# Centring and weighting of the embedded tokens: one VectorE instruction with two operations in place of two GpSimd instructions

## Chip, cores and metric

The kernel runs on one Trainium2 chip, on 8 cores. The 64 images are shared out, 8 to a core; every core runs the same program on its own images with its own copy of the weights, and the cores exchange nothing. The metric is the device time in microseconds of the slowest core. Engines are called as in the profile: PE (TensorE), DVE (VectorE), ACT (ScalarE), POOL (GpSimd), SP (SyncE, which here issues all DMAs).

## What is computed

Each image passes through an embedding with a float attention, a fixed-point attention and a mixture of 8 experts. The change touches the normalisation between the embedding and the float attention:

```python
tokens = jnp.einsum('npi,di->npd', patches, W_map) + b_map
tokens = jnp.concatenate([cls, tokens], axis=1) + positional_embeddings(SEQ, HIDDEN_D)[None]
mean = jnp.mean(tokens, axis=(-2, -1), keepdims=True)     # one mean for a whole image
var = jnp.var(tokens, axis=(-2, -1), keepdims=True)
x = (tokens - mean) / jnp.sqrt(var + LN_EPS) * ln_w + ln_b # ln_w, ln_b: one value per token and channel
```

The heads' q, k and v are made from x, and the attention's output is added to the tokens. After that come a fixed-point attention (12 heads, integers of 16 bits), and a router that picks 2 of 8 experts for every row.

## The kernel before

An image has 198 rows of 192 channels; they lie as two tiles of 99 partitions, so most steps of an image work on [99, 2, 192], which the profile prints as 99x384. Rows of the images are gathered into units of 256 for the router and the experts.

The work of an image is cut into some 145 steps with names of a stage: load (patches), embed, soft (float attention), qkv and fixed (fixed-point attention), move (DMAs through a scratch tensor in HBM, `heads_scratch`), and for a unit route and experts. `step_table` (from line 73) lists each step with the engine that runs it, its cost in ns, the steps that it comes after, and the PSUM bank that it fills; `either` rows may go to one of several engines (`load.low`, for one, to POOL at 1300 ns or to DVE at 770 ns; `soft.H`, `qkv.low` and `route.low` likewise). `Plan` then makes the order before anything runs: a list scheduler which goes through all steps of all 8 images once, keeps a clock for every engine, and always places the step that can start first, among those of its engine that can start within `WINDOW` (100 ns) the one of lowest rank. A rank is made of the image's number, minus the length of the chain behind the step, plus a constant of the stage (`BACK`) and one of the step (`EXTRA`: -15662.14 for `embed.xc`, 1412.0 for `embed.xw`). Of an `either` step it takes the engine on which it would end first. It knows of no contention between engines. Each engine's program is its list in that order: the engine works strictly in order, and waits on semaphores for what the others make. Where the plan sees PE idle, `kept_streaming` (L1239) puts in matmuls of ones that nobody reads.

The steps around the change, for image i:

- `embed.ptok0/1` (PE, L1015 to L1017): the patches' matmuls, with patches split into a high and a low part (`load.high`, L643, on ACT or DVE; `load.low`, L646, tile XT_low, on POOL or DVE).
- `embed.tok` (DVE, L1428), `embed.psum` (PE), `embed.negmean` (DVE, L1434): tokens with their sum, then minus the mean, one value in each partition.
- `embed.sq` (ACT, L1274), `embed.psq` (PE), `embed.var` (DVE, L1439), `embed.rstd` (POOL, L1721, tile rstdA): the variance and its inverse root.
- beside that chain: `embed.xc` (POOL, L1729), xn = tok - mean, and `embed.xw` (POOL, L1734), xn = xn * lnw in place. There is one buffer xn: `embed.xc` of image i waits for `embed.xn` of image i-1.
- `embed.xn` (DVE, L1450): xp = xn * rstd + lnb, after both chains. PE turns xp (L1003), and the float attention follows.

Other DVE steps that the prediction names: `soft.n2` (L1483, tile nms), `qkv.x2a` (L1537, four TENSOR_SCALAR instructions) and `route.x3` (L1590, the same for a unit), `fixed.H2` (L1573). `move.qk` writes `heads_scratch` after DVE made `parts`, and `move.heads` reads it back with 16 DMAs (SP, L949).

Of the kernel before, what the change touches and what calls it, by code (L numbers as in the profile page):

```python
# [12 lines left out]
ALU = mybir.AluOpType  # L13
# [4 lines left out]
W = 192  # L18
# [3 lines left out]
T = ROWS // 2  # L22
# [22 lines left out]
D_XT, D_TOK, D_STACK, D_V, D_H, D_H2, D_ROWS, D_XTC, D_ACC, D_HM, D_PARTS, D_HIGH = 2, 3, 2, 2, 3, 2, 3, 2, 2, 2, 4, 2  # L45
# [30 lines left out]
def step_table(images):  # L76
# [7 lines left out]
    def add(name, engine, ns, after="", fills=None, emptied_by=None):  # L84
        s.append((name, {engine: ns}, fills, emptied_by, after.split()))
# [15 lines left out]
    add("embed.psq", "PE", 370, "embed.sq", "G", "embed.var")  # L101
    add("embed.var", "DVE", 180, "embed.psq")
    add("embed.rstd", "POOL", 560, "embed.var")
    add("embed.xc", "POOL", 830, "embed.negmean embed.xn-1")
    add("embed.xw", "POOL", 1010, "embed.xc")
    add("embed.xn", "DVE", 640, "embed.rstd embed.xw embed.pxT0-1 embed.pxT1-1")
    add("embed.pxT0", "PE", 340, "embed.xn", "G", "embed.xT0")
    either("embed.xT0", {"ACT": 500, "DVE": 580}, "embed.pxT0 soft.pqk0-1 soft.pqk1-1 embed.pv-1")
# [320 lines left out]
def tower(nc, x, pos, base, ln_w, ln_b, wmap, w_a, w_b, b_b, w_p, b_p, w_r, b_r, w_e, b_e, cls, eye, out):  # L429
    images = x.shape[0]  # L430
    ctx = ExitStack()
    with ctx:
# [18 lines left out]
        lnw = sb("lnw", [T, 2, W])  # L451
# [14 lines left out]
        tok = sb("tok", [T, D_TOK, 2, W])  # L466
        rowsum = sb("rowsum", [T, D_TOK, 1])
        negmean = sb("negmean", [T, D_TOK, 1])
# [4 lines left out]
        xn = sb("xn", [T, 2, W])  # L473
# [111 lines left out]
        def done(step, image=0):  # L585

            return made_by(step, image), plan.count(step, image)
# [813 lines left out]
        def _(dve):  # L1401
            v = nc.vector
# [34 lines left out]
            def variance_kept(i):  # L1437
                dve.wait_ge(*done("embed.psq", i))
                v.tensor_scalar(varA[:, i % D_TOK], bank("embed.psq", i)[0:T, 0:1], 1.0 / NTOK, EPS, ALU.mult, ALU.add)\  # L1439
                    .then_inc(dve_done["embed"], 1)  # L1440

            def tokens_normed(i):
                dve.wait_ge(*done("embed.rstd", i))
                dve.wait_ge(*done("embed.xw", i))
                if i:

                    for k in (0, 1):
                        dve.wait_ge(*done(f"embed.pxT{k}", i - 1))
                in_heads = [rows.rearrange("p t (h e) -> p t h e", h=HEADS) for rows in (xn[:], lnb[:])]
                v.scalar_tensor_tensor(xp[:, :, :, 0:DH], in_heads[0], rstdA[:, i % D_TOK], in_heads[1], ALU.mult, ALU.add)\  # L1450
                    .then_inc(dve_done["embed"], 1)
# [236 lines left out]
            for rows in vB:  # L1688
                v.memset(rows[:], 0.0).then_inc(values_padded, 1)
            first_need = {"embed.xn": [(consts_made, FIRST_CONSTS)], "soft.q0": [done("setup.low_rows")], "soft.n2_0": [(consts_made, CONSTS)]}  # L1690
            run = {**Either(dve, "DVE").steps(), "embed.tok": tokens_kept, "embed.negmean": mean_kept,
                   "embed.var": variance_kept, "embed.xn": tokens_normed, "soft.q": lambda i, g: float_part(i, g, 0),
                   "soft.k": lambda i, g: float_part(i, g, 1), "soft.mx": row_maxima, "soft.rden": sums_inverted, "soft.hm": heads_divided,
                   "qkv.bn": qkv_stats, "qkv.mv": lambda i: row_moments("qkv", i, bnB, mvB),
                   "qkv.var": lambda i: row_variance("qkv", i, mvB, varB), "qkv.scale": qkv_scale,
# [16 lines left out]
        def _(pool):  # L1712
# [7 lines left out]
                d = i % D_TOK  # L1720
                q.tensor_tensor(rstdA[:, d], varA[:, d], halfneg[0:T, 0:1], ALU.pow).then_inc(pool_done["embed"], 1)  # L1721

            def tokens_centred(i):
                pool.wait_ge(*done("embed.negmean", i))
                if i:

                    pool.wait_ge(*done("embed.xn", i - 1))
                d = i % D_TOK
                q.tensor_tensor(xn[:], tok[:, d], negmean[:, d].unsqueeze(2).to_broadcast([T, 2, W]), ALU.add)\  # L1729
                    .then_inc(pool_done["embed"], 1)  # L1730

            def tokens_weighted(i):
                pool.wait_ge(*done("embed.xc", i))
                q.tensor_tensor(xn[:], xn[:], lnw[:], ALU.mult).then_inc(pool_done["embed"], 1)  # L1734

            def qkv_rstd(i):
                pool.wait_ge(*done("qkv.var", i))
                q.tensor_tensor(rstdB[:], varB[:], halfneg[0:T], ALU.pow).then_inc(pool_done["qkv"], 1)
# [22 lines left out]
            for made, rows in enumerate(bias_ones, len(fills)):  # L1761
                q.tensor_copy(rows, ones[BIAS, 0:1].to_broadcast([B_LOW + 1 - B_HIGH, rows.shape[1]]))\
                    .then_inc(consts_made, 1)
                pool.wait_ge(consts_made, made + 1)
            first_need = {"embed.xw": [(addends_loaded, 16 * ADDENDS)]}
            run = {**Either(pool, "POOL").steps(), "embed.rstd": embed_rstd, "embed.xc": tokens_centred,
                   "embed.xw": tokens_weighted, "qkv.rstd": qkv_rstd, "route.rstd": route_rstd,
                   "setup.place": placing}
            run_steps("POOL", run, first_need)


def numbered(step):
# [88 lines left out]
```

## Time and profile before

| | us |
|---|---|
| median of 3 runs | 334.76 |
| lowest and highest run | 333.59, 342.57 |
| the profiled execution, its own time | 337.82 |
| its span, slowest core (core 1) | 336.0 |
| spans of the 8 cores | 326.7 to 336.0 |

The profile is one execution, shown on its slowest core, core 1. A row of a timeline gives the start from the span's beginning and the length; "x4" are four instructions merged. Rows of groups give the busy time of all, the mean of one, and the idle time of the engine ahead of them with what ended it. Busy time of an instruction includes time in which it stood on its engine and got no data.

### The profile page before, as it was taken

What the parts mean: (1) busy time and instruction counts of PE and PEld (TensorE: products, weight loads), DVE (VectorE), ACT (ScalarE), POOL (GpSimd) and SP (SyncE); (2) the same over time, 40 slices, a digit from 0 to 9 for tenths busy, and PEclk for the clock granted to TensorE, in tenths of its full rate; (3) what the DMA queues carried; (4) which work ended last, traced back from release to release, by engine and by line L of the source; (5) the groups of instructions that cost most, each with busy time, mean ns of one, the idle gap of its engine ahead of it and who ended that gap; (6) DMA issues with size and microseconds to landing.
All of it is one profiled execution on the core that took longest, in us unless ns stands there. A gap on an engine that the chain in (4) does not pass through costs nothing.

```text
span 336.0 us, 8863 instructions; the slowest of 8 cores (326.7 to 336.0 us)
## 1 busy us (share of the span) xinstructions
PE 309.8 (92%) x3090; PEld 255.5 (76%) x3090; DVE 262.9 (78%) x719; ACT 211.0 (63%) x405; POOL 75.6 (22%) x122
## 2 busy tenths in 40 slices
PE   8988897799998989987999999998999999999896
PEld 8987676577876867875778678776687779888895
DVE  4369879865877686979669989779997996876786
ACT  4269585863877868877476798877977553540110
POOL 7526218532023011315011121000011311001110
PEclk9999997956997999999599999999999999999799
DMA  7947102110145222320131001224003223200000
GB/s 178 294 130 238 40 2 72 38 36 2 36 66 118 39 38 50 49 53 0 38 65 29 2 3 39 58 71 73 28 14 75 45 77 61 55 26 21 23 0 30
DMA packets 28902, 19.43 MB, mean 58 GB/s; under 512 B 21659, under 2 KB 25847, under 8 KB 28859
## 3 DMA queue, kind: packets, MB, share of 16 engines
q1 hardware_dynamic: 28859, 18.87, 23.6%
q8 instruction: 26, 0.43, 0.5%
q14 instruction: 17, 0.14, 0.1%
HBM read 13.99 MB, written 3.65 MB: 53 GB/s over the span
## 4 chain that ended last, share of the span: by engine, by line
PE 50%; DVE 17%; DMA 9%; SPq 9%; issue 7%; ACT 5%; POOL 1%; DVEq 0%; ACTq 0%; POOLq 0%
SPq L949 8%; PE G L1177 6%; PE G L1239 6%; DMA heads_scratch<-parts 6%; PE G L1003 5%; DVE nm L1477 4%; PE S L1077 4%; PE G L1206 3%; PE G L1053 3%; PE S L1155 2%; PE G L1057 2%; PE G L1055 2%; PE G L1056 2%; PE G L1054 2%; PE S L1166 2%
## 5 line engine op out<-in xcount | busy, mean ns | idle before, releaser
L1477 DVE TENSOR_REDUCE nm<-S 99x4 f32<-99x788 f32 x48 | 46.1, 970 | 9.3 <-PE S L1132 9.1
L1310 ACT ACTIVATE PA<-S 99x792 f32<-99x792 f32 x48 | 39.1, 831 | 8.9 <-PE S L1155 8.1
L1265 ACT ACTIVATE S<-S 99x792 int16<-99x792 f32 x48 | 38.6, 829 | 9.4 <-PE S L1166 9.0
L1680 DVE SCALAR_TENSOR_TENSOR acc<-G,gate,acc 128x192 f32<-128x192 f32 x91 | 37.4, 414 | 5.4 <-PE G L1057 3.3
L1464 DVE SCALAR_TENSOR_TENSOR stA<-hiA,Wa,S 128x396 fp32r<-128x396 f32 x48 | 29.2, 620 | 5.2 <-ACT hiA L1265 4.5
L1239 PE MATMUL G<-ones 99*99 99x99 f32 x278 | 30.7, 268 | 1.1 <-POOL ones L1759 1.1
L1239 PEld LDWEIGHTS G<-ones 99*99 99x99 f32 x278 | 29.4, 183 | 1.7 <-POOL ones L1759 1.1
L1015 PE MATMUL G<-W_map_high,XT_high 128*99 128x192 f32 x96 | 25.9, 270 | 0.5 <-ACT xTR L643 0.5
L646 POOL TENSOR_TENSOR XT_low<-XT,XT_high 128x588 fp32r<-128x588 f32 x11 | 15.8, 1433 | 44.1 <-ACT XT_high L643 32.2
L1017 PE MATMUL G<-W_map_high,XT_low 128*99 128x192 f32 x96 | 24.8, 258 | 0.0
L1016 PE MATMUL G<-W_map_low,XT_high 128*99 128x192 f32 x96 | 24.8, 258 | 0.0
L1177 PE MATMUL G<-SB,vB 99*32 99x198 f32 x384 | 22.3, 344 | 1.8 <-DVE SB L643 0.8
L1177 PE MATMUL G<-PA,vA 99*32 99x198 f32 x384 | 22.9, 353 | 0.5 <-ACT PA L1310 0.3
L1077 PE MATMUL S<-xTA,Wa 64*128 64x198 f32 x192 | 22.7, 362 | 0.7 <-DVE nm L1477 0.4
L1132 PE MATMUL S<-stA 64*99 64x198 f32 x192 | 18.9, 288 | 3.1 <-DVE stA L1464 2.8
L1265 ACT ACTIVATE hiA<-S 128x792 fp32r<-128x792 f32 x24 | 19.6, 829 | 3.4 <-PE S L1077 3.3
L1155 PE MATMUL S<-stA 64*99 64x198 f32 x192 | 19.8, 290 | 2.0 <-ACT stA L643 0.7
L643 ACT ACTIVATE stA<-G 2x396 fp32r<-2x396 f32 x37 | 18.2, 493 | 5.4 <-PE G L1003 4.1
L1053 PE MATMUL G<-We_high,xTC_high 128*128 128x384 f32 (+1 forms) x52 | 21.3, 410 | 0.2 <-DVE acc L1680 0.2
L1206 PE MATMUL G<-Wp,zB 128*99 128x192 f32 x96 | 18.9, 351 | 1.5 <-DVE zB L1555 1.5
L1166 PE MATMUL S<-stB 64*99 64x198 bf16 x192 | 16.5, 261 | 3.5 <-DMA stB<-heads_scratch 2.4
L1155 PEld LDWEIGHTS S<-stA 64*99 64x99 f32 x192 | 12.5, 165 | 9.1 <-issue 3.3
(194 smaller groups left out, 802.4 us busy)
## 6 DMA issues: line engine op xcount, KB each, us to landing
stB<-heads_scratch SPq DMA_DIRECT2D x128, 37.1 KB, 2.0
XT<-x_dram SPq DMA_DIRECT2D x16, 294.0 KB, 3.8
heads_scratch<-parts SPq DMA_DIRECT2D x8, 297.0 KB, 4.0
SB<-w_e_dram SPq DMA_DIRECT2D x1, 1536.0 KB
out_dram<-acc SPq DMA_DIRECT2D x6, 192.0 KB, 2.0
PA<-wmap_dram SPq DMA_DIRECT2D x2, 288.0 KB, 4.4
PA<-w_b_dram SPq DMA_DIRECT2D x1, 576.0 KB
rows<-H SPq DMA_DIRECT2D x4, 74.2 KB
```

What stands on the lines that cost most here:

```text
L949: sp.dma_start(stB[first:first + DH, d, :, s, :], heads[b]).then_inc(heads_spread[d], 16)
L1053: mm(dst, x_high[:, 0, rows], w_high[:, 0, columns], start=True, stop=False)
L1077: last = mm(b[:, pair, s * ROWS:(s + 1) * ROWS], Wqk[rows, g, s, :], xTA[rows, g, :], start=True, stop=True)
L1155: last = mm(s[0:T, h, t * ROWS:(t + 1) * ROWS], stA[rows, g, 1, pair, tile_rows(t)], stA[rows, g, 0, pair, :], start=True, stop=True)
L1177: last = mm(b[32 * j:32 * j + 32, 0:n], v[:, t, 4 * g + j, :], weights[0:T, pair, j % 2, t, :], start=(t == 0), stop=(t == 1))
L1206: last = mm(b[0:T, t * W:(t + 1) * W], zB[:, g, tile_rows(t)], Wp[:, g, :], start=(g == 0), stop=(g == GROUPS - 1))
L1239: mm(spare, ones[:], ones[:], start=True, stop=True)
L1265: return nc.scalar.activation(dst, src, ACT.Copy, scale=scale)
L1310: nc.scalar.activation(PA[0:T, (PAIRS * i + p) % D_PARTS].rearrange("p h c r -> p h (c r)"), bank(f"soft.psc{p}", i)[0:T, :, 0:2 * ROWS], ...
L1464: v.scalar_tensor_tensor(stA[:, g, s], hiA[:, (GROUPS * i + g) % D_HIGH, :, columns], low_rows[:, s:s + 1], bank(f"soft.pqk{g}", i)[:, :, ...
L1477: v.tensor_reduce(nm[:, (GROUPS * i + g) % 2, pair], scores[:, :, :, 1:], AX.X, ALU.max, negate=True)\
L1680: v.scalar_tensor_tensor(acc[:, d, t, :], bank(f"experts.pe{u}", i)[:, o + e * W:o + (e + 1) * W], gate[:, i % D_XTC, t, 2 * q + e:2 * q + ...
```

## The change

Step `embed.xc` is gone. `embed.xw` becomes one DVE scalar_tensor_tensor, xn = (tok + negmean) * lnw, with a cost of 640 ns in the table, after `embed.negmean` and `embed.xn` of the image before. POOL keeps `embed.rstd`. `BACK` and `EXTRA` stay as they are, so the DVE step has the constant 1412.0. The plan is made anew from the changed table.

```diff
--- before.py
+++ after.py
@@ -101,8 +101,7 @@
     add("embed.psq", "PE", 370, "embed.sq", "G", "embed.var")
     add("embed.var", "DVE", 180, "embed.psq")
     add("embed.rstd", "POOL", 560, "embed.var")
-    add("embed.xc", "POOL", 830, "embed.negmean embed.xn-1")
-    add("embed.xw", "POOL", 1010, "embed.xc")
+    add("embed.xw", "DVE", 640, "embed.negmean embed.xn-1")
     add("embed.xn", "DVE", 640, "embed.rstd embed.xw embed.pxT0-1 embed.pxT1-1")
     add("embed.pxT0", "PE", 340, "embed.xn", "G", "embed.xT0")
     either("embed.xT0", {"ACT": 500, "DVE": 580}, "embed.pxT0 soft.pqk0-1 soft.pqk1-1 embed.pv-1")
@@ -1439,6 +1438,16 @@
                 v.tensor_scalar(varA[:, i % D_TOK], bank("embed.psq", i)[0:T, 0:1], 1.0 / NTOK, EPS, ALU.mult, ALU.add)\
                     .then_inc(dve_done["embed"], 1)
 
+            def tokens_weighted(i):
+                dve.wait_ge(*done("embed.negmean", i))
+                if i:
+
+                    dve.wait_ge(*done("embed.xn", i - 1))
+                else:
+                    dve.wait_ge(addends_loaded, 16 * ADDENDS)
+                d = i % D_TOK
+                v.scalar_tensor_tensor(xn[:], tok[:, d], negmean[:, d], lnw[:], ALU.add, ALU.mult).then_inc(dve_done["embed"], 1)
+
             def tokens_normed(i):
                 dve.wait_ge(*done("embed.rstd", i))
                 dve.wait_ge(*done("embed.xw", i))
@@ -1689,7 +1698,7 @@
                 v.memset(rows[:], 0.0).then_inc(values_padded, 1)
             first_need = {"embed.xn": [(consts_made, FIRST_CONSTS)], "soft.q0": [done("setup.low_rows")], "soft.n2_0": [(consts_made, CONSTS)]}
             run = {**Either(dve, "DVE").steps(), "embed.tok": tokens_kept, "embed.negmean": mean_kept,
-                   "embed.var": variance_kept, "embed.xn": tokens_normed, "soft.q": lambda i, g: float_part(i, g, 0),
+                   "embed.var": variance_kept, "embed.xw": tokens_weighted, "embed.xn": tokens_normed, "soft.q": lambda i, g: float_part(i, g, 0),
                    "soft.k": lambda i, g: float_part(i, g, 1), "soft.mx": row_maxima, "soft.rden": sums_inverted, "soft.hm": heads_divided,
                    "qkv.bn": qkv_stats, "qkv.mv": lambda i: row_moments("qkv", i, bnB, mvB),
                    "qkv.var": lambda i: row_variance("qkv", i, mvB, varB), "qkv.scale": qkv_scale,
@@ -1720,19 +1729,6 @@
                 d = i % D_TOK
                 q.tensor_tensor(rstdA[:, d], varA[:, d], halfneg[0:T, 0:1], ALU.pow).then_inc(pool_done["embed"], 1)
 
-            def tokens_centred(i):
-                pool.wait_ge(*done("embed.negmean", i))
-                if i:
-
-                    pool.wait_ge(*done("embed.xn", i - 1))
-                d = i % D_TOK
-                q.tensor_tensor(xn[:], tok[:, d], negmean[:, d].unsqueeze(2).to_broadcast([T, 2, W]), ALU.add)\
-                    .then_inc(pool_done["embed"], 1)
-
-            def tokens_weighted(i):
-                pool.wait_ge(*done("embed.xc", i))
-                q.tensor_tensor(xn[:], xn[:], lnw[:], ALU.mult).then_inc(pool_done["embed"], 1)
-
             def qkv_rstd(i):
                 pool.wait_ge(*done("qkv.var", i))
                 q.tensor_tensor(rstdB[:], varB[:], halfneg[0:T], ALU.pow).then_inc(pool_done["qkv"], 1)
@@ -1762,11 +1758,9 @@
                 q.tensor_copy(rows, ones[BIAS, 0:1].to_broadcast([B_LOW + 1 - B_HIGH, rows.shape[1]]))\
                     .then_inc(consts_made, 1)
                 pool.wait_ge(consts_made, made + 1)
-            first_need = {"embed.xw": [(addends_loaded, 16 * ADDENDS)]}
-            run = {**Either(pool, "POOL").steps(), "embed.rstd": embed_rstd, "embed.xc": tokens_centred,
-                   "embed.xw": tokens_weighted, "qkv.rstd": qkv_rstd, "route.rstd": route_rstd,
+            run = {**Either(pool, "POOL").steps(), "embed.rstd": embed_rstd, "qkv.rstd": qkv_rstd, "route.rstd": route_rstd,
                    "setup.place": placing}
-            run_steps("POOL", run, first_need)
+            run_steps("POOL", run, {})
 
 
 def numbered(step):
```

## Rows read from the trace of the kernel before

**Rows 1.** Page, part 1: busy us, share of the span, instructions by engine.

```profile
PE 309.8 (92%) x3090; PEld 255.5 (76%) x3090; DVE 262.9 (78%) x719; ACT 211.0 (63%) x405; POOL 75.6 (22%) x122
```

**Rows 2.** Page, part 4: the chain that ended last, by engine.

```profile
PE 50%; DVE 17%; DMA 9%; SPq 9%; issue 7%; ACT 5%; POOL 1%; DVEq 0%; ACTq 0%; POOLq 0%
```

**Rows 3.** The cores: span and mean granted TensorE clock.

```profile
core 0: 328.8 us, clock 0.974
...
core 1: 336.0 us, clock 0.954
```

**Rows 4.** Windows, core 1: PE, PEld, DVE, ACT, POOL busy, then PEclk, DMA, GB/s.

```profile
56.00:70.00 14.00, 11.57 (x117) 8.47 (x118) 13.12 (x28) 10.62 (x22) 6.81 (x7) 0.87 0.08 23
...
70.00:84.00 14.00, 14.00 (x99) 11.48 (x99) 7.30 (x16) 6.36 (x14) 4.59 (x6) 0.60 0.09 23
...
98.00:112.00 14.00, 12.05 (x125) 9.64 (x126) 9.52 (x29) 10.72 (x20) 3.92 (x6) 0.88 0.47 89
...
196.00:210.00 14.00, 13.80 (x153) 11.06 (x153) 12.77 (x37) 12.27 (x25) 3.63 (x5) 1.00 0.10 24
```

**Rows 5.** Groups by form, POOL: xcount | busy us, mean ns | idle before, releaser.

```profile
L1734 POOL TENSOR_TENSOR xn<-xn,lnw 99x384 f32<-99x384 f32 x8 | 10.2, 1277 | 0.7
...
L1729 POOL TENSOR_TENSOR xn<-tok,negmean 99x384 f32<-99x384 f32 x8 | 7.5, 941 | 25.7 <-DVE negmean L1434 25.7
```

**Rows 6.** Groups by form, DVE, columns as in rows 5.

```profile
L1450 DVE SCALAR_TENSOR_TENSOR xp<-xn,rstdA,lnb 99x384 f32<-99x384 f32 x8 | 5.9, 732 | 1.0 <-POOL rstdA L1721 1.0
...
L1483 DVE TENSOR_TENSOR nms<-nm,nms 99x8 fp32r<-99x8 f32 x24 | 5.8, 242 | 1.9 <-ACT nms L643 1.8
...
L1573 DVE SCALAR_TENSOR_TENSOR H<-o,H 99x384 f32<-99x384 int32 x8 | 4.4, 555 | 0.1
```

**Rows 7.** Timeline around image 0: start us, us, engine, operation, [idle before <-releaser].

```profile
16.13 1.00 POOL L1734 TENSOR_TENSOR xn<-xn,lnw 99x384 f32<-99x384 f32 x1
...
16.70 0.16 DVE L1439 TENSOR_SCALAR varA<-G 99x1 f32<-99x1 f32 x1 [1.62 <-PE G L1068]
...
17.09 0.57 POOL L1721 TENSOR_TENSOR rstdA<-varA,halfneg 99x1 f32<-99x1 f32 x1
...
17.63 1.29 POOL L646 TENSOR_TENSOR XT_low<-XT,XT_high 128x588 fp32r<-128x588 f32 x1
...
17.76 1.57 DVE L1450 SCALAR_TENSOR_TENSOR xp<-xn,rstdA,lnb 99x384 f32<-99x384 f32 x1 [0.22 <-POOL rstdA L1721]
```

**Rows 8.** Timeline around image 1.

```profile
30.47 1.27 POOL L1729 TENSOR_TENSOR xn<-tok,negmean 99x384 f32<-99x384 f32 x1 [0.24 <-DVE negmean L1434]
...
30.97 0.79 DVE L1483 TENSOR_TENSOR nms<-nm,nms 99x8 fp32r<-99x8 f32 x1
```

**Rows 9.** Timeline around image 3, and one undisturbed group of L1537 (last row).

```profile
62.91 3.44 DVE L1537 TENSOR_SCALAR x<-H,mvB,scaleB 99x192 f32<-99x192 f32 x4
...
63.10 1.35 POOL L646 TENSOR_TENSOR XT_low<-XT,XT_high 128x588 fp32r<-128x588 f32 x1 [1.18 <-ACT XT_high L643]
...
64.40 0.83 POOL L1729 TENSOR_TENSOR xn<-tok,negmean 99x384 f32<-99x384 f32 x1
...
65.31 0.99 POOL L1734 TENSOR_TENSOR xn<-xn,lnw 99x384 f32<-99x384 f32 x1
...
90.30 1.12 DVE L1537 TENSOR_SCALAR x<-H,mvB,scaleB 99x192 f32<-99x192 f32 x4
```

**Rows 10.** Timeline around image 6.

```profile
154.26 1.31 POOL L1729 TENSOR_TENSOR xn<-tok,negmean 99x384 f32<-99x384 f32 x1
...
154.70 2.51 DVE L1590 TENSOR_SCALAR x<-rows,mvC,rstdC 128x192 f32<-128x192 f32 x4
```

**Rows 11.** The chain in order of time: start us, us, what.

```profile
63.20 3.15 DVE x L1537 x3
...
86.55 5.78 DMA heads_scratch<-parts
...
156.62 0.59 DVE x L1590 x2
```

## The prediction

> **What bounds the kernel now.** I read the busy times first. PE is busy for 92% of the span, DVE for 78%, POOL for 22% [rows 1]. Read by itself that says: PE is the limit, POOL is idle, so taking work from POOL and giving it to DVE moves it the wrong way. The chain of waits corrects it: PE holds 50% of it, DVE 17%, the DMAs and their issue 18%, ACT 5%, POOL 1% [rows 2]. So no engine is the limit alone; work is handed between engines in fixed order, and DVE's time reaches the end at about one microsecond in six, POOL's hardly at all. The windows show where DVE has room: it is busy 13.12 of 14 us from 56 to 70 and 12.77 from 196 to 210, but 7.30 from 70 to 84 and 9.52 from 98 to 112 [rows 4]. Last the cores: all run the same program, yet core 0 takes 328.8 us at a mean clock of 0.974 and core 1 336.0 at 0.954 [rows 3]. The clock of 2.4 GHz falls to 1.2 for stretches, the time of a core follows, and the slowest core is the metric.
>
> **What is removed.** Sixteen POOL instructions, 10.2 and 7.5 us, 17.7 in all [rows 5]. Does anything wait for them? The second one has no idle time of note ahead of it, the first waits for negmean; behind them `embed.xn` waits for rstdA and for nothing else that the profile shows (1.0 us of idle in all, put down to rstdA [rows 6]). So xn was nearly always there first: the two are hidden behind squares, sum and root. Only in image 0 does POOL's order cost something: varA was written at 16.86 (16.70 + 0.16), rstdA started at 17.09, as the weighting ended at 17.13 [rows 7]. That is 0.27 us.
>
> But they cost on another engine, and this is what a share of busy time hides. The four instructions of L1537 take 1.12 us as a group where POOL is still, and 3.44 in image 3, where POOL runs XT_low, then the centring, then the weighting beside them [rows 9]. With the two gone XT_low still holds them until 64.45; one of the four is done by then, the other three need three quarters of 1.12, 0.84 us, so the group ends at about 65.3 instead of 66.35: 1.05 us back. In image 6 the like group of L1590 takes 2.51 beside the centring [rows 10]; against 1.12 that is 1.39. In image 1 an nms of mean 0.24 takes 0.79 and ends as the centring ends [rows 6, 8]: 0.55. Together 3.0 us of DVE's 262.9 are waiting for these POOL instructions.
>
> The Trainium skill has the rule behind it ("SBUF — State Buffer", Who interferes with whom): DVE and GpSimd share a pair of ports, taken for a whole instruction, and the loser blocks fully; it counts among DVE's takers the tensor_scalar forms in a two-port mode and every instruction with two SBUF inputs against a GpSimd instruction that reads SBUF. The groups above agree, with 3.44 against 1.12 us. The same rule speaks against the change, as the new instruction reads two tensors of SBUF and can be held by XT_low; were it held each time, the sum would be that of the slower rival below.
>
> **What is added.** Eight DVE instructions with two SBUF inputs on 99x384. The nearest rows are H<-o,H, same tile and two SBUF inputs, 0.555 us, and xp<-xn, mean 0.732 with one of 1.57 among the eight, so 0.62 for the other seven [rows 6, 7]. I take 0.56: 8 x 0.56 = 4.5 us of DVE. The other end is 1.57, the xp that ran beside XT_low. DVE's busy time should thus rise by only 4.5 - 3.0 = 1.5, to about 264, and POOL's fall to 75.6 - 17.7 = 58.
>
> What of it lies on the path, image by image, if the order stayed as it is:
> - Image 0: DVE idles 1.62 us before varA [rows 7], the new step fits in; gain 0.27.
> - Image 1: 0.56 added, 0.55 given back by nms: 0.
> - Image 2, in the dense window 56 to 70: between 0 and 0.56, I take 0.3.
> - Image 3: xp is due only in the window from 70 to 84, half empty, so the step is covered, and L1537 stands in the chain for 3.15 us [rows 4, 11]: gain 1.05.
> - Images 4 and 5: covered (4.5 us free in the window 98 to 112; for 5 I take the same): 0, at most 0.56 each.
> - Image 6: of the 1.39 only what is in the chain can count, and the chain has 0.59 of L1590 [rows 11]: gain 0.6.
> - Image 7, dense window from 196: 0.3, at most 0.56.
>
> Sum: -0.27 - 1.05 - 0.6 + 0.3 + 0.3 = -1.3 us. The ends: -3.3 if all relief (3.0 + 0.27) comes through and all new steps are covered, +4.5 if none comes and none is covered.
>
> **The order.** It doesn't stay. The plan sees 555 ns more on DVE eight times, sees POOL free, and knows nothing of the ports: in its account the change is a loss of 4.5 us on DVE and the relief isn't there. From image 0 on each step is placed by clocks that have moved by half a microsecond, against windows of 100 ns, so positions on all engines, the engine of an `either` step, the banks and the number of fillers change, while ranks stay. `embed.xw` has a constant 17 us later than `embed.xc` had, but it is still ranked ahead of `embed.xn` (constant 23199), so it should not be what xp waits for. The chance that the new order's waits fall better is there, but the bigger pieces that an order must hide can only be hidden or laid bare. I price that by two rows. One is a transfer of parts to `heads_scratch` without cover, 5.78 us [rows 11]. The other is the clock: core 1 lost 336.0 x 0.046 = 15.5 us of clock, core 0 328.8 x 0.026 = 8.5; seven more, with the same order, and a span 7.2 us longer [rows 3]. A step placed otherwise opens gaps on PE elsewhere, and after the looser stretch from 56 the clock is at 0.60 from 70 to 84 [rows 4]. I take one such loss, the middle of 5.8 and 7.2, 6.5 us, as the cost of the new order; 0 and 13 (both) are its ends.
>
> Forecast: 337.8 - 1.3 + 6.5 = 343.0 on the profiled execution's own scale. That execution lay 3.1 above the median of the runs (337.82 to 334.76), so 339.9 us, 1.5% slower. A measurement of this kernel can tell about 2% from no change, that is below 328.1 and above 341.5.
>
> **The rivals.**
> - *The order costs nothing*: only the direct sum, 334.76 - 1.3 = 333.5 us. For it: POOL is 1% of the chain and fillers take up some of PE's time, so there is slack to absorb shifts. Against: the kernel's span already varies by 9 us between cores with equal order.
> - *DVE becomes what ends last.* The new step stands in DVE's strict order; whatever follows it (maxima, stA, xp) waits while it is held by an XT_low on POOL, and POOL, emptied, is given more `load.low`, `qkv.low` and `soft.H` steps by the plan, each a new collision. Price: 8 x 1.57 = 12.6 us, no relief reaching the end, less 0.27: +12.3, so 347 us. It decides from the point where a POOL step beside the new one is the rule, over four of eight: four held and four not are 8.5, which is 343.0, over the bound. For it: image 0 shows such a hold, and the windows of images 2 and 7 have no room. Against: xp, of the same form, was held once in eight.
> - *Relief and a kinder order*: the whole 3.3 us comes back, and the slowest core has core 0's clock, 7.2 us less than core 1's in this execution: 337.8 - 10.5 = 327.3. On the scale of the median that can't be had in full, since the lowest run is 333.6; I set 328. For it: core 0 shows it is possible. Against: it needs two gains.
>
> **How the numbers follow.** The forecast's case 0.42, no cost of order 0.21, DVE last 0.27, relief with a kinder order 0.10. The likeliest is 339.9, whose own range, the order term from 3 to 10, is 336 to 343; it spreads 0.28 within 2% and 0.14 above. The second gives 0.19 within and 0.02 faster, the third 0.23 slower and 0.04 within, the fourth 0.07 faster and 0.03 within. So faster 0.09, within 2% 0.54, slower 0.37. The range takes in the second case and most of the third and leaves out the tails: 330 to 348.
>
> **What would show it.** In the profile of the changed kernel: POOL near 58 us and without L1729 and L1734; eight DVE instructions xn<-tok,negmean,lnw of 0.55 to 0.62 us, longer only beside POOL; DVE at 263 to 266; L1537 and L1590 groups at 1.1 us except beside XT_low; rstdA of image 0 starting right after varA. The order term shows as longer waits of PE and DVE for one another or for the scratch DMAs, at places that have no link with xn, and as more or fewer stretches at the low clock. It is wrong if DVE's busy time rises by 4 us or more (no relief), if the new instruction takes over 0.7 us (its price), if xp waits for it (its rank), or if the span falls although DVE's waits grow.

## The result and the profile after

The changed kernel takes 356.62 us (median; the forecast said 339.9, range 330 to 348), before 334.9 on the same chips. The ratio is 1.067, 95% interval 1.060 to 1.073: 21.7 us slower where the forecast had 5.1, and outside its range. In some executions the cores of a die, or the whole program, run slower at a lower clock; ratios, intervals and mean spans leave these out where nothing else is said, and two profiles shown below (the later nms, and the gap filled) are of such executions.

Page, part 1 of the profile after, taken on core 0, to be read against [rows 1]:

```profile
PE 328.9 (93%) x3154; PEld 271.1 (77%) x3154; DVE 264.9 (75%) x728; ACT 208.1 (59%) x401; POOL 60.5 (17%) x109
```

POOL fell from 75.6 to 60.5 us and DVE rose from 262.9 to 264.9. Those are nearly the 58 and 264 of the forecast. By its groups POOL runs fewer XT_low in the new order (9 instead of 11) and more of the H steps (5 instead of 2). So the engines do the work that was expected of them, and the span is still 18 us longer. PE's busy time rose by 19; 5 of it are fillers (30.7 us in 278 before, 35.9 in 324 after, by their groups), the rest is the same work. A busy time that grows with equal work is the first sign of a slower clock. The chain of waits (part 4 of the page) fits that, against [rows 2]: DVE's share went down and PE's up.

```profile
PE 57%; DVE 12%; DMA 8%; SPq 8%; issue 7%; ACT 6%; POOL 1%; DVEq 0%; ACTq 0%; POOLq 0%
```

Of the view of the cores the slowest and the fastest (mean granted clock behind the span):

```profile
core 0: 354.0 us, clock 0.904
...
core 4: 341.1 us, clock 0.945
```

All eight lie at 0.904 to 0.945; before, the eight were at 0.953 to 0.990 ([rows 3] show two of them). The four windows of [rows 4], now of core 0 (PE, PEld, DVE, ACT, POOL busy; then the granted clock in the third column from the end):

```profile
56.00:70.00 14.00, 12.32 (x92) 9.55 (x91) 12.26 (x30) 10.66 (x22) 5.95 (x5) 0.66 0.16 44
70.00:84.00 14.00, 13.31 (x91) 9.69 (x92) 6.67 (x15) 6.80 (x13) 0.00 (x0) 0.50 0.00 1
98.00:112.00 14.00, 12.91 (x129) 10.94 (x126) 11.13 (x23) 10.72 (x21) 2.95 (x3) 0.88 0.60 84
196.00:210.00 14.00, 13.76 (x168) 10.01 (x165) 10.81 (x31) 12.85 (x26) 0.00 (x0) 1.00 0.13 25
```

From 70 to 84 PE runs at half clock throughout, and is busy for 13.31 of 14 us with 91 matmuls; POOL has nothing at all to do. DVE and ACT, with 6.7 and 6.8 us, wait for PE.

The instruction itself, in the groups by form and in the view of its tile (minimum, median, maximum in ns), against [rows 5, 6]:

```profile
L1449 DVE SCALAR_TENSOR_TENSOR xn<-tok,negmean,lnw 99x384 f32<-99x384 f32 x8 | 4.9, 614 | 0.2
...
L1459 DVE SCALAR_TENSOR_TENSOR xp<-xn,rstdA,lnb 99x384 f32<-99x384 f32 x8 | 6.0, 751 | 0.1
```

```profile
L1449 DVE SCALAR_TENSOR_TENSOR xn<-tok,negmean,lnw x8: 601/617/620, 15.2 to 204.0; 99x384 f32<-99x384 f32 x8
```

It takes 0.614 us, not 0.56: the nearer of the two rows was xp<-xn without its held one, 0.62. And it is never held; all eight lie between 601 and 620 ns. xp is as before, one of eight held. Around image 0, against [rows 7]:

```profile
15.17 0.62 DVE L1449 SCALAR_TENSOR_TENSOR xn<-tok,negmean,lnw 99x384 f32<-99x384 f32 x1
...
16.76 0.16 DVE L1438 TENSOR_SCALAR varA<-G 99x1 f32<-99x1 f32 x1 [0.96 <-PE G L1067]
...
17.00 0.57 POOL L1730 TENSOR_TENSOR rstdA<-varA,halfneg 99x1 f32<-99x1 f32 x1 [2.52 <-DVE varA L1438]
...
17.66 1.72 DVE L1459 SCALAR_TENSOR_TENSOR xp<-xn,rstdA,lnb 99x384 f32<-99x384 f32 x1
```

The new step stands in what was an idle gap of DVE (0.96 us of it are left ahead of varA). rstdA starts 0.24 us behind the start of varA, where before it was 0.39 (17.09 - 16.70).

### The profile page after: what moved, and what is told of

Same layout as the page of the kernel before. It is cut to its first block, busy times and chain, and to the rows that moved or that the text cites. A ratio compares the mean times of both kernels' runs of the same rounds, so it can differ in the third digit from the quotient of the medians.

```text
span 354.0 us, 8983 instructions; the slowest of 8 cores (341.1 to 354.0 us)
## 1 busy us (share of the span) xinstructions
PE 328.9 (93%) x3154; PEld 271.1 (77%) x3154; DVE 264.9 (75%) x728; ACT 208.1 (59%) x401; POOL 60.5 (17%) x109
## 4 chain that ended last, share of the span: by engine, by line
PE 57%; DVE 12%; DMA 8%; SPq 8%; issue 7%; ACT 6%; POOL 1%; DVEq 0%; ACTq 0%; POOLq 0%
PE G L1176 9%; SPq L948 7%; PE G L1002 7%; PE G L1238 6%; DMA heads_scratch<-parts 4%; PE G L1205 3%; PE S L1154 3%; DMA rows<-H 3%; DVE nm L1486 3%; PE S L1076 3%; PE G L1052 3%; PE S L1165 3%; PE S L1131 2%; DVE acc L1689 2%; PE G L1054 2%
## 5 line engine op out<-in xcount | busy, mean ns | idle before, releaser
L1238 PE MATMUL G<-ones 99*99 99x99 f32 x324 | 35.9, 268 | 2.5 <-POOL ones L1755 1.1
L1238 PEld LDWEIGHTS G<-ones 99*99 99x99 f32 x324 | 33.5, 181 | 4.1 <-POOL ones L1755 1.1
L1176 PE MATMUL G<-SB,vB 99*32 99x198 f32 x384 | 24.5, 372 | 2.6 <-DVE SB L642 1.8
L1176 PE MATMUL G<-PA,vA 99*32 99x198 f32 x384 | 26.3, 395 | 0.1
L1154 PE MATMUL S<-stA 64*99 64x198 f32 x192 | 21.1, 314 | 4.7 <-ACT PA L1309 2.5
L642 DVE CAST SB<-S 99x792 f32<-99x792 int16 x32 | 18.1, 567 | 8.7 <-ACT S L1264 8.5
L1154 PEld LDWEIGHTS S<-stA 64*99 64x99 f32 x192 | 13.9, 188 | 11.5 <-issue 3.7
L642 ACT ACTIVATE stA<-G 2x396 fp32r<-2x396 f32 x39 | 19.2, 493 | 5.2 <-PE G L1002 3.7
L1165 PE MATMUL S<-stB 64*99 64x198 bf16 x192 | 17.9, 282 | 3.9 <-DMA stB<-heads_scratch 3.4
L1131 PE MATMUL S<-stA 64*99 64x198 f32 x192 | 19.8, 302 | 0.7 <-ACT PA L1309 0.7
L1076 PEld LDWEIGHTS S<-xTA,Wa 64*128 64x128 f32 x192 | 16.8, 201 | 4.1 <-issue 3.3
```

Source lines behind the costliest of these rows:

```text
L642: return nc.scalar.activation(dst, src, ACT.Copy) if self.key == "ACT" else nc.vector.tensor_copy(dst, src)
L1076: last = mm(b[:, pair, s * ROWS:(s + 1) * ROWS], Wqk[rows, g, s, :], xTA[rows, g, :], start=True, stop=True)
L1154: last = mm(s[0:T, h, t * ROWS:(t + 1) * ROWS], stA[rows, g, 1, pair, tile_rows(t)], stA[rows, g, 0, pair, :], start=True, stop=True)
L1165: last = mm(s[0:T, h, t * ROWS:(t + 1) * ROWS], st[:, 1, tile_rows(t)], st[:, 0, :], start=True, stop=True)
L1176: last = mm(b[32 * j:32 * j + 32, 0:n], v[:, t, 4 * g + j, :], weights[0:T, pair, j % 2, t, :], start=(t == 0), stop=(t == 1))
L1238: mm(spare, ones[:], ones[:], start=True, stop=True)
```

## The experiments

Times vary between chips and sessions, so each kernel was measured beside the kernel before, and the ratio is what counts. "Lost clock" below is worked out for a core and an execution as its span times (1 - its mean granted clock): the time that a core at 354.0 us and 0.904 has lost is 34.0 us.

**The order kept, the instruction changed.** The plan is made from the table of before; then its lists are edited.

```diff
+        for i in range(images):
+            self.order["POOL"].remove(("embed.xc", i))
+            self.order["POOL"].remove(("embed.xw", i))
+            at = self.order["DVE"].index(("embed.negmean", i)) + 1
...
+            self.order["DVE"].insert(at, ("embed.xw", i))
```

> The instruction alone: the plan is made from the table of before, then both POOL steps are taken out of its lists and the new DVE step is put right behind embed.negmean of the same image. All other positions, banks and fillers are those of before. Theory A (the new order costs the time, the instruction nearly nothing): the direct sum of the prediction, -1.3 us, so 331 to 337 us, ratio 0.99 to 1.005, DVE busy about 264 us, L1537-like groups at 1.1 us except beside XT_low, mean clocks of the cores 0.95 to 0.98. Rival B (the instruction on DVE costs it): 350 us or more, as in the changed kernel.

Ratio 0.986 (0.971 to 1.001), 335.84 us beside 340.5. The instruction costs nothing that this measurement can see; whether it gains anything stays open, as the interval reaches 1. Its page, part 1, and two of its groups by form:

```profile
PE 305.5 (93%) x3090; PEld 252.0 (76%) x3090; DVE 263.4 (80%) x727; ACT 210.4 (64%) x405; POOL 58.6 (18%) x106
```

```profile
L1553 DVE TENSOR_SCALAR x<-H,mvB,scaleB 99x64 f32<-99x64 f32 x16 | 4.9, 308 | 0.0
...
L1499 DVE TENSOR_TENSOR nms<-nm,nms 99x8 fp32r<-99x8 f32 x24 | 4.8, 201 | 1.6 <-ACT nms L649 1.5
```

DVE's total is 263.4: 4.9 us were added for xn, and it rose by 0.5. So 4.4 us that other DVE instructions had spent standing behind POOL are back: nms from a mean of 242 to 201 ns [rows 6] over 24, the short ones of the L1553 group (L1537 before) from 417 to 308, while the long ones went from 410 to 436. Of the two groups that the prediction priced, the one of image 3 takes 2.09 us instead of 3.44 (1.35 back, 1.05 forecast), and the one of image 6, now at 152 us, 1.11 instead of 2.51 (1.40 back, 1.39 forecast). Relief and added work nearly cancel. The group of image 3, timeline, against [rows 9]:

```profile
63.97 2.09 DVE L1553 TENSOR_SCALAR x<-H,mvB,scaleB 99x192 f32<-99x192 f32 x4
```

**The new order, the instructions of before.** The changed kernel's plan, with the two POOL steps put back in place of the DVE one.

```diff
+        for i in range(images):
+            self.order["DVE"].remove(("embed.xw", i))
...
+            pool[at:at] = [("embed.xc", i), ("embed.xw", i)]
```

> The order alone: the plan of the changed kernel, with the two POOL instructions of before in place of the DVE one; they are put into POOL's list where its plan reaches the end of embed.negmean. Theory A: 352 to 360 us, ratio 1.05 to 1.08, mean clocks 0.90 to 0.95. Rival B: 334 to 342 us. If both parts share the loss, 343 to 350.

360.34 us beside 340.5, medians of all executions. No ratio with an interval was formed; the two comparable executions of this kernel (359.4 and 361.29) and the three of before (336.73 to 337.87) have means that stand 1.068 apart, as the changed kernel's 1.067. The order alone makes all of the loss.

**No step changed, another order.** One number in the planner's table, by 20 ns. Steps and their code are those of before; the plan changes their order, the engine of some `either` steps (eight fewer on ACT and eight more on DVE in the first of the two) and the planned fillers (106 before, then 126 and 123).

```diff
-    add("embed.sq", "ACT", 1170, "embed.negmean embed.sq-1")
+    add("embed.sq", "ACT", 1190, "embed.negmean embed.sq-1")
```

> No instruction is changed: only the cost of embed.sq in the planner's table is 1190 instead of 1170 ns, and the plan is made anew with the same constants. Theory A (any new order under the old constants can lose like this): 345 to 362 us, clocks lower than before's 0.95 to 0.99. Rival B, or a rival that ties the loss to the place of the centring: within 1% of before, 332 to 338.

Ratio 1.085 (1.069 to 1.101).

```diff
-        add(f"soft.hm{g}", "DVE", 300, f"soft.rden{g} soft.H-{D_HM}")
+        add(f"soft.hm{g}", "DVE", 280, f"soft.rden{g} soft.H-{D_HM}")
```

> As the last one, by another entry: the cost of soft.hm is 280 instead of 300 ns in the table, nothing else. By the planner's own clocks this order is the shorter one of the two. Theory A: 340 to 352 us, between before and the last one. Rival: within 1% of before.

Ratio 1.032 (1.010 to 1.054). Two kernels with the very steps of before lose 3 and 8.5% by a step of 20 ns in a price. The change's 6.7% lies between them, and no run here shows a part of it that belongs to the centring.

The planner itself had said something of this. Its plan has a length, the end of the last step by its own clocks (`Plan.time` of each kernel), which is known before anything runs. Beside it the mean span over all cores of the comparable executions:

| | plan, us | mean span, us |
|---|---|---|
| before | 309.5 | 329.7 |
| soft.hm by 20 ns | 315.8 | 339.8 |
| changed kernel | 318.2 | 348.8 |
| embed.sq by 20 ns | 322.4 | 357.7 |

So a change that adds 4.4 us of DVE in the planner's account (8 x 0.555) came out as a plan 8.7 us longer, and the four spans lie in the order of the plans. The spans grow by 1.6 to 2.2 times what the plans do; the planner knows neither ports nor the clock.

**Where the order's time goes.** Over all cores and executions that were compared, the mean span and the mean lost clock are (output of a small calculation on the spans and clocks of the runs; the last columns are a straight line through the cores, span against lost clock):

```
                                    cores  span   lost   line
before                                176  329.7   9.0   321.8 + 0.88 x lost
order kept, instruction changed        16  326.3   4.1   323.0 + 0.81 x lost
changed kernel                         32  348.8  25.9   326.0 + 0.88 x lost
new order, instructions of before      16  351.3  28.3   327.7 + 0.83 x lost
```

Cores with the same program differ, and they differ by 0.8 to 0.9 us for each microsecond of lost clock. Before and after stand 19.1 us apart: (25.9 - 9.0) x 0.88 = 14.9 of that goes with the clock, and 326.0 - 321.8 = 4.2 is left for the new order's waits at equal clock. Where the two meet in lost clock, at 15 to 20 us, the cores of before take 335.3 (six of them) and those of the changed kernel 340.5 (six). The split is an estimate: the lines are drawn out to a clock that no core of the changed kernel had, and the plan, which has no clock in it, grew by 8.7. So the waits are some 4 to 9 us and what goes with the clock some 10 to 15. This is a reading of runs, not yet a cause: a gap on PE may lower the clock, or both may come from something else. The next runs go at that.

**More fillers, and none.** FILLER and KEPT_FREE decide how many matmuls of ones stand in PE's expected gaps.

```diff
-    FILLER, KEPT_FREE, FILLED = 170.0, 100.0, 1.0
+    FILLER, KEPT_FREE, FILLED = 110.0, 0.0, 1.0
```

> The changed kernel in its own order, with more filler matmuls on PE (the planner's FILLER 110 for 170 ns and KEPT_FREE 0 for 100, some 280 for 130 after the first group); nothing else moves. Theory A2 (most of what the new order loses it loses as granted clock): mean clocks rise from 0.90 to 0.95 towards 0.96 to 0.98 and the time falls by 8 to 15 us, to 340 to 348. Rival (the new order loses by its waits, the clock only follows them, and fillers can't mend it): clocks may rise, the time stays within 3 us of 356.6 or goes up.

Ratio 1.105 (1.084 to 1.125). The plan has 259 fillers now in place of 138. The clocks of the profiled execution rose only to 0.929 to 0.950, and the time went up by some 15 us; the fillers stand in PE's way. The expectation was wrong: the clock can't be bought everywhere at this price.

> Control: the kept order with the DVE step, and the same rule for more fillers. Its clocks are 0.97 to 0.995 already. Theory A2: nothing to gain, within 1% of the kept order's ratio of 0.986, so 0.98 to 0.995. Rival (fillers stand in PE's way): 1.00 to 1.02.

Ratio 1.024 (0.995 to 1.052), with clocks of 0.975 to 0.994. The interval is wide, but the mean span went from 326.3 to 339.6 us at nearly the same lost clock (4.1 and 4.8): the control says the same, the cost is the fillers' own.

```diff
-    FILLER, KEPT_FREE, FILLED = 170.0, 100.0, 1.0
+    FILLER, KEPT_FREE, FILLED = 170.0, 1e6, 1.0
```

> The kept order with the DVE step and without the planned fillers; only the first group of 40 stays. Theory A2: gaps on PE now bring the clock down, mean clocks 0.90 to 0.94, and the time rises by 10 to 20 us, ratio 1.02 to 1.05. Rival (the clock follows the order and not the activity of PE): clocks stay at 0.97 or above, ratio 0.98 to 0.99.

Ratio 1.004 (0.997 to 1.012). The clocks fell to 0.926 to 0.955, less far than expected, and the time rose by 2% over the order kept and not by 3 to 6. Lost clock went from 4.1 to 21.4 us and the mean span only from 326.3 to 332.7. What the fillers win in clock they partly cost in time. That a low clock costs little where PE has little to do would fit this; no run here shows it stretch by stretch.

> The changed kernel in its own order without the planned fillers, the counterpart of the kept order without them: both then run at a low clock, so what is left between them is the order's own waits. Theory A2 (clock is most of the loss): ratio to before 1.02 to 1.05, within 4 us of where the changed kernel would be with the clock of before, so 340 to 350. Rival (the waits of the new order are the loss, at any clock): 355 us or more, ratio 1.06 or more, as far above the kept order without fillers (1.004) as the changed kernel is above the kept order (1.067 to 0.986).

Ratio 1.058 (1.036 to 1.081), between the two expectations. The new order loses 35.1 us of clock even here, 14 more than the kept order without fillers. So fillers don't decide between the orders; the new one loses clock in both forms. And lost clock isn't a price by itself: against the changed kernel with its fillers this one lost 9 us more of clock, and its mean span was 345.9 instead of 348.8. The slopes of 0.8 to 0.9 hold among the cores of one program, not from one program to another.

**One gap, in and out.** These look at a single place. In the kernel before, L1537 stands 3.44 us behind POOL [rows 9], the nms behind it is late, and PE waits. The view of waits of core 0, 62 to 70 us, before and then with the order kept:

```profile
PE G L1003 <- DVE nms L1483: 1.7, 1, 1.7
```

```profile
PE G L1009 <- DVE nms L1499: 1.0, 1, 1.0
```

Same order, same place: 1.7 us of waiting became 1.0 (1.7 on all eight cores before, 0.8 to 1.0 on the eight of the order kept). The windows from 70 to 73 us, four cores of before and four of the order kept (mean clock in the third column from the end, matmuls in brackets behind PE busy):

```profile
70.00:73.00 3.00, 3.00 (x21) 2.88 (x18) 1.81 (x6) 1.75 (x6) 1.27 (x1) 0.50 0.14 23
...
70.00:73.00 3.00, 3.00 (x22) 2.56 (x18) 1.71 (x5) 2.04 (x6) 1.37 (x1) 0.50 0.01 2
...
70.00:73.00 3.00, 3.00 (x33) 2.64 (x33) 1.94 (x6) 2.71 (x8) 1.20 (x1) 0.91 0.22 47
...
70.00:73.00 3.00, 3.00 (x38) 2.33 (x30) 1.97 (x6) 2.29 (x7) 1.36 (x1) 0.93 0.12 15
```

```profile
70.00:73.00 3.00, 2.91 (x43) 2.52 (x41) 2.80 (x8) 2.15 (x7) 2.09 (x3) 1.00 0.22 58
...
70.00:73.00 3.00, 3.00 (x21) 2.86 (x18) 1.54 (x6) 1.77 (x6) 1.01 (x1) 0.50 0.28 83
...
70.00:73.00 3.00, 2.92 (x38) 2.60 (x41) 2.96 (x7) 2.49 (x7) 2.05 (x3) 1.00 0.15 27
...
70.00:73.00 3.00, 2.88 (x40) 2.31 (x39) 2.60 (x7) 1.94 (x6) 2.09 (x4) 1.00 0.31 85
```

Before, the clock is down here on all eight cores, on six of them at 0.50 or 0.55; with the order kept on one of eight (the second row). A core runs 32 to 43 matmuls in these 3 us at the full clock and 20 to 22 at the half (over the eight cores of either). So a gap that is 0.7 us shorter goes with a full clock behind it. How much of the order kept's better time that explains, the next run tells.

Putting the gap back, with nothing held by POOL:

```diff
+        k = next(k for k in dve[dve.index(("qkv.x2a", 0)):] if k[0].startswith("soft.n2"))
+        dve.remove(k)
+        dve.insert(dve.index(("qkv.x2", 0)) + 1, k)
```

> The other way round: the kept order with the DVE step, and one nms (soft.n2_2 of image 1) moved behind hm and x2 on DVE, about 0.7 us later, so that PE waits for it 1.7 us as in the kernel before, in place of 1.0. Nothing is blocked by ports here. Theory: the clock falls from about 68 us on most cores, for 3 to 14 us, as in the kernel before; lost clock 5.4 goes to 9 to 12 us and the ratio from 0.986 to 0.995 to 1.005. Rival (clock independent of such a wait): clocks as in the kept order, ratio 0.985 to 0.99.

```profile
PE G L1013 <- DVE nms L1503: 1.7, 1, 1.7
```

The wait is 1.7 us again (1.5 to 1.7 over the cores), and the clock is at 0.50 from 70 to 73 us on five of eight cores; on a sixth it was down before that, and on two it stayed full. The ratio is 0.998 (0.984 to 1.012), where the rival had 0.985 to 0.99; the intervals of the two kernels overlap, so the time points to the theory and doesn't prove it. In size the expectation was missed: lost clock went from 4.1 to 6.1 us (from 5.4 to 7.4 over all executions), not to 9 to 12, and the mean span from 326.3 to 327.6, where the kernel before has 9.0 and 329.7. So this gap explains about two of the five microseconds of clock that the order kept had won, and the rest has other causes that no run here isolates. The clocks of this one execution show direction only.

In the changed kernel the corresponding place is at 59 us. PE, core 0, timeline, and the wait:

```profile
58.37 0.42 PE L1154 MATMUL S<-stA 64*99 64x198 f32 x4
60.23 0.43 PE L1154 MATMUL S<-stA 64*99 64x198 f32 x4 [1.44 <-ACT PA L1309]
```

```profile
PE S L1154 <- ACT PA L1309: 1.4, 1, 1.4
```

First attempt: the patches' copies on ACT ahead of PA, and the POOL steps behind them, moved later.

```diff
+        moved = [("load.high0", 4), ("load.high1", 4)]
...
+        at = act.index(("soft.hi0", 2)) + 1
+        act[at:at] = moved
```

> The changed kernel with one thing moved: ScalarE's two copies XT_high of image 4, and the two XT_low on POOL behind them, come some 14 us later. They stand ahead of the exponentials PA for which PE waits 1.4 us at 58.8 on all cores, right where the clock falls on all 8 cores for 14 to 31 us. Theory (a wait of PE brings the clock down and the clock is the price): PE's wait there shrinks to about 0.2 us, the low stretch from about 61 is gone or short on most cores, mean lost clock falls from 26 to 10 to 18 us, time 340 to 350. Rival (the wait costs what it lasts): the stretch stays and the time falls by 1 to 2 us, 354 to 356.

```profile
PE S L1165 <- ACT PA L1320: 1.4, 1, 1.4
```

Ratio 1.068 (1.054 to 1.082). The wait is as long as it was, so this run removed nothing and tells nothing about the clock. The reading of what PA was late for was wrong: in both kernels PA runs right behind hiA on ACT, and hiA starts within 0.15 us of the matmuls that write its input, so the copies ahead of it held up nothing.

Second attempt: the gap is filled and nothing moves.

```diff
+                if (step, i) == ("soft.psc1", 1):
+                    kept_streaming("soft.pnm1", 1, 7)
-                if (step, i) != plan.order["PE"][0]:
+                if (step, i) not in (plan.order["PE"][0], ("soft.pnm1", 1)):
                     kept_streaming(step, i, plan.fillers(step, i))
```

> The changed kernel in its own order with one gap filled: seven filler matmuls (1.3 us at the full clock) run on a free bank in the place where PE waits 1.4 us for the exponentials PA at 58.8, in place of the three that stood one step later. No step of the kernel moves and none waits longer. Theory (a gap on PE brings the clock down there, and the low stretch is the price): the stretch that begins at about 61 us on all 8 cores, 14 to 31 us long, is gone or begins later on most of them, mean lost clock falls from 26 by 6 to 12 us, and the time by 5 to 10, to 346 to 352, ratio 1.035 to 1.055. Rival (the clock falls there for another reason, such as what PE did earlier): the stretch stays, ratio 1.06 to 1.07.

Ratio 1.046 (1.040 to 1.052) against the change's 1.067 (1.060 to 1.073). Seven matmuls that compute nothing, in a gap of 1.4 us, take off 2%, though the two kernels were measured in different sessions. PE of core 2 at that place (a filler is recorded twice):

```profile
58.80 0.43 PE L1154 MATMUL S<-stA 64*99 64x198 f32 x4
59.16 1.47 PE L1238 MATMUL G<-ones 99*99 99x99 f32 x14
60.67 0.43 PE L1154 MATMUL S<-stA 64*99 64x198 f32 x4
```

The windows from 66 to 69 us, three cores of the changed kernel and four with the gap filled:

```profile
66.00:69.00 3.00, 3.00 (x18) 2.23 (x17) 1.59 (x7) 1.90 (x5) 0.00 (x0) 0.50 0.00 0
...
66.00:69.00 3.00, 3.00 (x27) 2.50 (x24) 1.78 (x8) 2.37 (x5) 0.00 (x0) 0.80 0.00 0
...
66.00:69.00 3.00, 3.00 (x19) 2.23 (x17) 1.48 (x7) 1.96 (x4) 0.00 (x0) 0.50 0.00 0
```

```profile
66.00:69.00 3.00, 3.00 (x19) 2.11 (x18) 2.48 (x10) 1.66 (x2) 0.54 (x1) 0.50 0.00 0
...
66.00:69.00 3.00, 3.00 (x37) 2.25 (x39) 2.97 (x12) 2.78 (x5) 0.55 (x1) 1.00 0.00 0
...
66.00:69.00 3.00, 3.00 (x40) 2.19 (x38) 2.97 (x11) 2.75 (x6) 0.55 (x1) 1.00 0.00 0
...
66.00:69.00 3.00, 3.00 (x34) 2.21 (x36) 2.97 (x12) 2.77 (x5) 0.54 (x1) 1.00 0.00 0
```

With the gap open all eight cores are down, seven at 0.50 and one at 0.80; with it filled three run at 1.00, with 34 to 40 matmuls instead of 18 to 28. Over the executions compared, lost clock fell from 25.9 to 17.6 us and the mean span from 348.8 to 342.3. On five cores the clock still fell, and later low stretches, such as the one between 240 and 270 us, are still there. Two details differ from the expectation. The low stretch of the changed kernel lasted from 7 us (core 2) to some 30, not from 14. And one wait did grow: the three fillers taken from the next place had covered a part of PE's wait for nms near 62 us, which was at most 0.4 us and is now 1.1 on all eight cores. The run shows that the gap in this place costs several times its length; it doesn't show at what length of a gap the clock falls.

**Other constants for the changed kernel.** A random search over them for an order that is short by the planner's own clocks (308.5 us in the first draw, 309.5 in the second); the steps are the changed kernel's.

```diff
-    BACK = {"move": -83187.38, "setup": 211728.2, ...
+    BACK = {'move': -132711.04, 'setup': 364019.84, ...
...
-    STAGGER, WINDOW = 27607.5, 100.0
+    STAGGER, WINDOW = 27092.83, 100.0
```

> The changed kernel with other constants (BACK, EXTRA, STAGGER, STAY, LEAN), found by a random search over them for a short plan by the planner's own clocks; the instructions are those of the changed kernel. Theory A (the loss is a matter of constants that fit another table): 328 to 342 us, ratio 0.97 to 1.01. Rival (a DVE step of 0.61 us per image can't be placed well in this kernel except by luck): over 345.

Ratio 0.963 (0.948 to 0.979), 326.18 us: faster than both kernels. Two of its cores, the second of them the slowest:

```profile
core 0: 316.9 us, clock 0.994
...
core 1: 320.7 us, clock 0.983
```

The same search from another start, and the same for the kernel before:

> The changed kernel with constants from another start of the same search; by the planner's own clocks as long as the kernel before. Theory A: 325 to 345 us, ratio 0.96 to 1.02, so the first searched form was no single lucky order. Rival (lucky order): over 345.

341.67 us beside 337.33 by the medians of all executions, no common ratio. That is within the expected band, some 5% behind its sibling, and no faster than the kernel before. The plans of the two draws differ by 1.0 us, their mean lost clock is 3.3 us in the first and 20.8 in the second (over all its executions).

> The kernel before, with both steps on POOL, and constants from the same kind of random search. It tells how much of the searched form's gain comes from the search and how much from the DVE step. If from the search alone: as fast as the searched form with the DVE step, ratio 0.96 to 0.97. If the DVE step brings what the kept order showed: 1 to 2% slower than that form, 0.975 to 0.99. If the search finds little for a table that the constants already fit: 0.99 to 1.01.

Ratio 1.013 (0.995 to 1.032): no gain, though by the planner's own clocks this order was shorter than that of before (307.0 against 309.5). So the plan's length gave warning where it grew by 6 us and more; differences of 1 to 3 us between plans tell nothing. With one or two draws of each it stays open how much of the 3.7% belongs to the DVE step. What is shown is that the instruction doesn't stand in the way of a faster kernel.

## Why the prediction was wrong

- **POOL's two instructions are hidden, and rstdA of image 0 waits 0.27 us for them.** Right that they are hidden, as with the order kept nothing became late. The 0.27 was mis-sized: rstdA never starts at the very end of varA, and of the 0.39 us from varA's start to its own 0.24 are left in the changed kernel, so 0.15 were POOL's.
- **They hold DVE through the ports, 3.0 us.** Right in kind, mis-sized: 4.4 us came back (263.4 = 262.9 + 4.9 - 4.4). The sum took three places; image 3 gave 0.3 more than forecast, and about 1.1 came from places without a row of their own in it.
- **The new instruction, 0.56 us.** 0.614, 0.4 us more over eight. Taking the int32 row for the nearest was the error; xp<-xn has the same types.
- **DVE at 264, POOL at 58.** 264.9 and 60.5; with the order kept 263.4 and 58.6, so the rest is the planner's choice of engines.
- **The direct sum, -1.3 us.** The kept order measured -1.4%, 4.7 us, with an interval from -2.9% to +0.1%. The reason is another than the forecast's: at equal clock the kept order is no faster (323.0 against 321.8 at no lost clock). The gain goes with the clock, 9.0 us of lost clock to 4.1, for which the forecast had no term in this sum; the place at 68 us explains about two of these five.
- **The order's cost, 6.5 us.** This is the step that failed. Measured: 19.1 us over the mean of all cores, 21.7 by the medians of the slowest. The forecast saw both terms and took the middle of the two: waits, set at 5.8, of which the lines above leave 4.2, and the clock, set at 7.2, with which 14.9 go by the same lines (by the plan's lengths the waits are up to 8.7, and the clock's part is 10). Taking one of the two as likeliest, and both as the far end at 13, was a choice without a row behind it. The clock's term was taken from two cores of one order; those show how one order varies, not how far another order can fall. The wait's row was not what grew either: the transfers of parts to `heads_scratch` hold 4% of the chain after, 6% before. And the account of the plan stopped at the 4.5 us of DVE: the plan made from the changed table is 8.7 us longer, more than the whole term, and could have been read before the run.
- **The rivals.** That DVE ends last, held by XT_low again and again, gave 347 us and was nearest in time, but by luck; it is refuted in its mechanism: no xn was held in eight (601 to 620 ns), POOL got fewer XT_low and not more, and DVE's share of the chain fell from 17 to 12%. That the order costs nothing is refuted by the order alone at 1.068. A kinder order exists (0.963), but under other constants.
- **The rule of the ports.** The Trainium skill ("SBUF — State Buffer", Who interferes with whom) says that an instruction of DVE with two SBUF inputs contends with a GpSimd instruction that reads SBUF, and that tensor_scalar can contend too, in a two-port mode. It was weighed as a danger for the new instruction; the traces show it elsewhere in the changed kernel. Timeline, POOL and DVE:

```profile
56.66 2.61 POOL L645 TENSOR_TENSOR XT_low<-XT,XT_high 128x588 fp32r<-128x588 f32 x2 [4.07 <-ACT XT_high L642]
...
58.10 1.20 DVE L1528 TENSOR_SCALAR varB<-mvB 99x2 f32<-99x2 f32 x1
...
59.35 1.75 DVE L645 TENSOR_TENSOR We_low<-SB,We_high 128x1544 fp32r<-128x1544 f32 x1
...
59.38 2.28 POOL L1734 TENSOR_TENSOR rstdB<-varB,halfneg 99x2 f32<-99x2 f32 x1
```

A TENSOR_SCALAR on two values, 0.165 us as a rule, takes 1.20 beside XT_low, and the rstdB that needs its result takes 2.28 beside We_low, DVE's instruction with two SBUF inputs that ran until 61.10. varB ends as XT_low does (59.27), and rstdB 0.56 us behind We_low. These agree with the rule, and with the second half of it for varB, if that instruction ran in such a mode, which no view shows. Which step is held is a matter of the order, and the planner knows nothing of it.

## What to carry to other kernels

When an order comes out of a planner whose constants were fitted to one table, an edit of the table is first of all a new order: compare the lengths of the two plans (8.7 us more here, before any run), measure the edit with the old order held, and price the new order from runs of equal instructions and other orders (20 ns in a price moved this kernel by 3 and by 8.5%), not from single rows. Read the granted clock before anything else when PE's busy time grows with equal work; a gap of 1.4 us on PE cost several times its length here (6.5 us of mean span came back), and the cheapest test is to fill that one gap with idle matmuls, not all of them. An engine with little busy time is not free to use or to relieve: look at what its instructions stretch on the engine that shares its ports.

## What was not expected of the hardware

- A wait of PE of 1.7 us instead of 1.0, in the same order, goes with a half clock behind it on eight cores instead of one; the wait put back by hand, on six. In the changed kernel a gap of 1.4 us stands ahead of a low stretch on all eight, and filling it kept three of them at the full clock and took 6.5 us off the mean span.
- The same program on eight cores spreads by 13 us (341.1 to 354.0) along with the clock, 0.945 to 0.904.
- A low clock isn't always paid for in full: without fillers the kept order lost 17 us more of clock and 6.4 us of time, and the changed kernel 9 us more of clock while its mean span fell by 2.9.
- Why the clock stays down for longer on one core than on another that runs the same instructions stays open.
